# Residual and bias additions on VectorE instead of GpSimd, and a re-laid order of steps around the mixer

**Profile.** One profiled execution on the slowest core, in us unless ns is written; L12 is line 12 of the kernel. 1 busy time (PEld: TensorE's weight loads), 2 busy tenths in 40 slices (PEclk: granted clock), 3 DMA queues, 4 the chain that ended last, 5 costly groups with the idle time before them and its releaser, 6 DMA issues.

```text
span 250.4 us, 6238 instructions; the slowest of 8 cores (247.2 to 250.4 us)
## 1 busy us (share of the span) xinstructions
PE 228.6 (91%) x2557; PEld 168.4 (67%) x2567; DVE 186.6 (75%) x392; ACT 123.2 (49%) x267; POOL 74.7 (30%) x80
## 2 busy tenths in 40 slices
PE   8589999975969699999999999999999899999994
PEld 3235444663558466899958766665546599999994
DVE  0845999998967999995569989889828477359621
ACT  2107799712295936752043846677573275015400
POOL 4268343000000111830114565505592520032000
PEclk9999999999799999999999999999999999999999
DMA  5999600000040018500000000000000000000011
GB/s 159 305 323 335 238 6 1 5 5 3 3 168 8 1 27 270 208 0 3 0 1 3 3 0 3 0 3 0 3 3 0 1 3 0 3 0 0 4 42 42
DMA packets 3388, 13.64 MB, mean 54 GB/s; under 512 B 384, under 2 KB 800, under 8 KB 2720
## 3 DMA queue, kind: packets, MB, share of 16 engines
q1 hardware_dynamic: 3360, 13.25, 15.9%
HBM read 12.72 MB, written 0.52 MB: 53 GB/s over the span
## 4 chain that ended last, share of the span: by engine, by line
PE 59%; DVE 26%; issue 5%; ACT 4%; POOL 3%; DMA 2%; SPq 0%; DVEq 0%; ACTq 0%; POOLq 0%
PE ring L1601 14%; PE ring L1584 12%; PE attn_out L1803 4%; PE ring L1569 3%; DVE stats L1037 3%; PE ring L1754 3%; PE ring L1723 3%; PE ring L1778 3%; PE ring L1708 2%; PE attn_out L1870 2%; DMA cols_ident_twiddles<-in_tables 2%; DVE v_ones L1301 2%; PE ring L1641 2%; PE ring L1736 2%; PE ring L1513 2%
## 5 line engine op out<-in xcount | busy, mean ns | idle before, releaser
L662 POOL TENSOR_TENSOR rstd<-rstd,minus_half 128x2 f32<-128x2 f32 (+1 forms) x12 | 9.4, 781 | 100.0 <-DVE rstd L1043 80.9
L1870 PE MATMUL attn_out<-zeros 128*128 128x512 bf16 x89 | 24.3, 412 | 2.5 <-DVE zeros L1028 1.2
L1241 DVE TENSOR_REDUCE maxes<-ring 128x2 f32<-128x512 f32 (+4 forms) x35 | 24.5, 758 | 1.8 <-PE ring L1736 1.8
L1358 DVE TENSOR_TENSOR hidden_low<-decay_blocks,hidden_high 128x512 fp32r<-128x512 f32 x24 | 19.4, 807 | 0.8
L880 ACT ACTIVATE decay_blocks<-ring,up_bias 128x256 f32<-128x256 f32 x32 | 13.4, 471 | 13.1 <-PE ring L1584 13.1
L1601 PE MATMUL ring<-w_down,hidden_high 128*128 128x256 f32 x64 | 18.2, 284 | 0.0
L1601 PE MATMUL ring<-w_down_low,hidden_high 128*128 128x256 f32 x64 | 18.1, 283 | 0.0
L1601 PE MATMUL ring<-w_down,hidden_low 128*128 128x256 f32 x64 | 18.1, 283 | 0.0
L1584 PE MATMUL ring<-z_t_low,w_up 128*128 128x256 f32 x64 | 17.9, 280 | 0.0
L1870 PEld LDWEIGHTS attn_out<-zeros 128*128 128x128 bf16 x99 | 9.5, 103 | 12.3 <-issue 3.5
L1356 DVE CAST hidden_high<-decay_blocks 128x512 fp32r<-128x512 f32 x24 | 10.8, 450 | 6.1 <-ACT decay_blocks L880 6.1
(11 more groups left out here) (220 smaller groups left out, 667.9 us busy)
## 6 DMA issues: line engine op xcount, KB each, us to landing
w_mlp<-in_wm SPq DMA_DIRECT2D x2, 1024.0 KB, 9.0
w_mlp<-in_w_exp_t SPq DMA_DIRECT2D x1, 1028.0 KB, 12.2
v_ones<-in_w_con SPq DMA_DIRECT2D x1, 1024.0 KB, 14.9
w_attention<-in_w_attn SPq DMA_DIRECT2D x1, 1024.0 KB, 5.6
w_mlp<-in_low_up SPq DMA_DIRECT2D x1, 1016.0 KB, 10.1
w_attention<-in_low_down SPq DMA_DIRECT2D x1, 1016.0 KB, 20.4
x_in<-in_x SPq DMA_DIRECT2D x1, 512.0 KB, 4.5
w_k<-in_wk SPq DMA_DIRECT2D x1, 512.0 KB, 16.3
```

The source lines that it names most:

```text
L1241: nc.vector.tensor_reduce(maxes[:, t % 2, qt, MAX_ROW[gs[0]]:MAX_ROW[gs[-1]] + 1:step], src, AX_X, ALU.max).then_inc(*one(maxs))
L1358: nc.vector.tensor_tensor(low, src, high.bitcast(F32), ALU.subtract).then_inc(*one(hidden_low))
L1870: mm(obank[0], zeros[:, 0:P], zeros[:, :], start=True, stop=True)
```

**Timings so far.**

| | before |
|---|---|
| time, median of 3 runs | 253.07 us (251.65 to 254.59) |
| the profiled execution: time, span of its slowest core | 252.2 us, 250.4 us |
| TensorE products busy | 228.6 us (91%) |
| VectorE busy | 186.6 us (75%) |
| ScalarE busy | 123.2 us (49%) |
| GpSimd busy | 74.7 us (30%) |
| chain that ended last | TensorE 59%, VectorE 26%, issue 5%, ScalarE 4%, GpSimd 3%, DMA 2% |
| GpSimd: `xbf` at 101.64 us | 2.81 us |
| GpSimd: the two of `xbm` from 199.41 us | 2.53 us together |
| GpSimd: `xbg` at 223.99 us | 2.40 us |

**Task.**

```python
x = x + _L0_attn_a_ref(_layernorm(x), ...)   # the mixer: r, k, v, decay and gate from token-shifted blends,
                                             # a scan over time, a norm, a gate, an output projection
x = x + _L0_ffn_ref(_layernorm(x), ...)      # feed-forward (F): 256 -> 1024, butterflies, gelu, 1024 -> 256
x = x + _L0_attn_b_ref(_layernorm(x), ...)   # attention of 16 heads, and an MLP (M)
x = x + _L0_ffn_ref(_layernorm(x), ...)      # the last block (G): the feed-forward again, same weights
```

```python
def _L0_ffn_ref(x, ...):
    h = jnp.einsum('bsd,dh->bsh', x, W_exp) + b_exp
    h = butterfly(h, up_weights, D_HIDDEN)
    h = jax.nn.gelu(h + up_bias, approximate=False)
    h = butterfly(h, down_weights, D_HIDDEN)
    y = jnp.einsum('bsh,hd->bsd', h, W_con) + b_con
    return y + down_bias

# end of _L0_attn_b_ref
    x = x + attn_out
    h = _layer_norm(x, ln2_g, ln2_b)
    h = jax.nn.gelu(h @ W1 + b1, approximate=False) @ W2 + b2
    return x + h
```

**Modification.** The steps `xbf`, `xbm` and `xbg` are done by VectorE with the same operations, instead of GpSimd. In the list, `A(5,0)` goes behind the next two `warm(2)`, `hu(1,5)` and `hu(1,6)`; `xbf` goes from behind `hd(2,7)` to behind `up(F,1,1)`. `up(F,0,0)` is written in another part of the list but keeps its order, and START is only wrapped otherwise. Nothing else is changed; `xbo` stays on GpSimd.

```diff
 MIXER = """
-    v(0,0) A(2,0) hu(1,3) v(0,1) A(2,1) hu(1,4) v(1,0) A(3,0) A(3,1) warm(2) v(1,1) A(4,0) warm(2) A(4,1) A(5,0)
-    warm(2) warm(2) hu(1,5) hu(1,6) A(5,1) hu(1,7) ga(0) ga(1) A(6,0) A(6,1) place A(6,2) warm(2) warm(2) A(6,3)
+    v(0,0) A(2,0) hu(1,3) v(0,1) A(2,1) hu(1,4) v(1,0) A(3,0) A(3,1) warm(2) v(1,1) A(4,0) warm(2) A(4,1)
+    warm(2) warm(2) hu(1,5) hu(1,6) A(5,0) A(5,1) hu(1,7) ga(0) ga(1) A(6,0) A(6,1) place A(6,2) warm(2) warm(2)
...
-    hd(2,6) norm(F,1) hd(2,7) xbf clear_maxes selections
+    biases hd(2,6) norm(F,1) hd(2,7) clear_maxes selections up(F,0,0)
 """
 FFN = """
-    up(F,0,0) up(F,0,1) zt(F,1) fin(0) fin(1) up(F,0,2) up(F,0,3) up(F,1,0) clear_values up(F,1,1) up(F,1,2)
+    up(F,0,1) zt(F,1) fin(0) fin(1) up(F,0,2) up(F,0,3) up(F,1,0) clear_values up(F,1,1) xbf up(F,1,2) up(F,1,3)
...
@@ block.gpsimd
-                elif kind == "xbf":
-                    pool.wait_ge(bias_f_ready.h, 1)
-                    pool.wait_ge(*after(z_ready["F"], NT))
-                    plus(xa[:, :, :], xa[:, :, :], bias_f).then_inc(*one(xbf_ready))
...
-                elif kind == "xbm":
-                    pool.wait_ge(*after(z_ready["M"], NT))
-                    pool.wait_ge(*after(xs_step, 1))
-                    ts = slice(2 * at[0], 2 * at[0] + 2)
-                    nc.gpsimd.tensor_tensor(xb[:, ts, :], x[:, ts, :], xb[:, ts, :], ALU.add).then_inc(*one(xbm_ready))
-                elif kind == "xbg":
-                    pool.wait_ge(*after(m_ready, 2))
-                    plus(xb[:, :, :], x[:, :, :], bias_f).then_inc(*one(xbg_ready))
...
@@ block.vector
+            def plus(out_, a_, bias):
+                return nc.vector.tensor_tensor(out_, a_, bias[:, :].unsqueeze(1).to_broadcast([P, NT, D]),
+                                               ALU.add)
...
+                elif kind == "xbf":
+                    dve.wait_ge(bias_f_ready.h, 1)
+                    dve.wait_ge(*after(z_ready["F"], NT))
+                    plus(xa[:, :, :], xa[:, :, :], bias_f).then_inc(*one(xbf_ready))
+                elif kind == "xbm":
+                    dve.wait_ge(*after(z_ready["M"], NT))
+                    dve.wait_ge(*after(xs_step, 1))
+                    ts = slice(2 * at[0], 2 * at[0] + 2)
+                    nc.vector.tensor_tensor(xb[:, ts, :], x[:, ts, :], xb[:, ts, :], ALU.add).then_inc(*one(xbm_ready))
+                elif kind == "xbg":
+                    dve.wait_ge(*after(m_ready, 2))
+                    plus(xb[:, :, :], x[:, :, :], bias_f).then_inc(*one(xbg_ready))
```

More of the change, by code:

```diff
@@ L95 @@
     warm(18) norm(A,0) norm(A,1) zt(A,0) zt(A,1) warm(5) mix0(0) mix0(1) low(up,0) low(up,1) low(up,2) low(up,3)
[L96 to L99, removed]
@@ L100 @@
-    hd(1,6) hd(1,7) mix(3,1) x5(0,1) mix(4,1) blend(3,1) hu(0,0) w(1) x5(3,1) x5(4,1) blend(4,1) hu(0,1) hu(0,2)
-    w(2) k(3,0) k(3,1) w(3) tree r(0) r(1) hu(0,3) hu(0,4) r(2) hu(0,5) hu(0,6) A(0,0) hu(0,7) A(1,0) hu(1,0)
-    r(3) A(0,1) hu(1,1) A(1,1) hu(1,2)
+    low(up,4) low(up,5) xl(0) x5(1,0) x5(2,0) x5(1,1) x5(2,1) blend(1,0) mix(1,0) xl(1) blend(1,1) mix(1,1)
+    warm(4) fin(2) blend(2,0) mix(2,0) blend(2,1) mix(2,1) hd(0,0) hd(0,1) fin(3) blend(0,0) hd(0,2) hd(0,3)
+    x5(0,0) wa x5(3,0) x5(4,0) mix(0,0) hd(0,4) hd(0,5) hd(0,6) hd(0,7) k(0,0) k(0,1) mix(3,0) blend(3,0)
@@ L103 @@
+    hd(1,0) hd(1,1) hd(1,2) k(1,0) k(1,1) blend(4,0) mix(4,0) hd(1,3) hd(1,4) hd(1,5) w(0) mix(0,1) k(2,0)
+    k(2,1) blend(0,1) hd(1,6) hd(1,7) mix(3,1) x5(0,1) mix(4,1) blend(3,1) hu(0,0) w(1) x5(3,1) x5(4,1)
+    blend(4,1) hu(0,1) hu(0,2) w(2) k(3,0) k(3,1) w(3) tree r(0) r(1) hu(0,3) hu(0,4) r(2) hu(0,5) hu(0,6)
+    A(0,0) hu(0,7) A(1,0) hu(1,0) r(3) A(0,1) hu(1,1) A(1,1) hu(1,2)
 """
 MIXER = """
-    v(0,0) A(2,0) hu(1,3) v(0,1) A(2,1) hu(1,4) v(1,0) A(3,0) A(3,1) warm(2) v(1,1) A(4,0) warm(2) A(4,1) A(5,0)
@@ L106 @@
-    warm(2) warm(2) hu(1,5) hu(1,6) A(5,1) hu(1,7) ga(0) ga(1) A(6,0) A(6,1) place A(6,2) warm(2) warm(2) A(6,3)
-    A(7,0) A(7,1) A(7,2) A(7,3) hu(2,0) low(down,0) hu(2,1) kt(0) kt(1) kt(2) kt(3) s(0) hu(2,2) s(1) hu(2,3)
-    s(2) hu(2,4) hu(2,5) o(0) o(1) norm(N,0) hu(2,6) hu(2,7) norm(N,1) low(down,1) g gates upb warm(6)
+    v(0,0) A(2,0) hu(1,3) v(0,1) A(2,1) hu(1,4) v(1,0) A(3,0) A(3,1) warm(2) v(1,1) A(4,0) warm(2) A(4,1)
+    warm(2) warm(2) hu(1,5) hu(1,6) A(5,0) A(5,1) hu(1,7) ga(0) ga(1) A(6,0) A(6,1) place A(6,2) warm(2) warm(2)
@@ L109 @@
+    A(6,3) A(7,0) A(7,1) A(7,2) A(7,3) hu(2,0) low(down,0) hu(2,1) kt(0) kt(1) kt(2) kt(3) s(0) hu(2,2) s(1)
+    hu(2,3) s(2) hu(2,4) hu(2,5) o(0) o(1) norm(N,0) hu(2,6) hu(2,7) norm(N,1) low(down,1) g gates upb warm(6)
     low(down,2) rows low(down,3) ogt(0) tw(0) low(down,4) hd(2,0) ogt(1) low(down,5) back(0) tw(1) tw(2) ao(0)
-    ao(1) tw(3) warm(13) norm(F,0) hd(2,1) hd(2,2) hd(2,3) hd(2,4) hd(2,5) zt(F,0) warm(4) back(1) table(gelu) biases
-    hd(2,6) norm(F,1) hd(2,7) xbf clear_maxes selections
+    ao(1) tw(3) warm(13) norm(F,0) hd(2,1) hd(2,2) hd(2,3) hd(2,4) hd(2,5) zt(F,0) warm(4) back(1) table(gelu)
@@ L112 @@
+    biases hd(2,6) norm(F,1) hd(2,7) clear_maxes selections up(F,0,0)
 """
 FFN = """
-    up(F,0,0) up(F,0,1) zt(F,1) fin(0) fin(1) up(F,0,2) up(F,0,3) up(F,1,0) clear_values up(F,1,1) up(F,1,2)
-    up(F,1,3) dn(F,0,0) dn(F,0,1) dn(F,0,2) dn(F,0,3) norm(B,0) dn(F,1,0) dn(F,1,1) z(0) dn(F,1,2) zt(B,0)
-    dn(F,1,3) proj(0,0,0) norm(B,1) table(exp) proj(0,1,0) warm(8) rot(0,0,low) rot(0,1,low) zt(B,1) warm(5)
-    fold(0,0,low) fold(0,1,low) split(0,0,low) split(0,1,low)
+    up(F,0,1) zt(F,1) fin(0) fin(1) up(F,0,2) up(F,0,3) up(F,1,0) clear_values up(F,1,1) xbf up(F,1,2) up(F,1,3)
@@ L118 @@
+    dn(F,0,0) dn(F,0,1) dn(F,0,2) dn(F,0,3) norm(B,0) dn(F,1,0) dn(F,1,1) z(0) dn(F,1,2) zt(B,0) dn(F,1,3)
+    proj(0,0,0) norm(B,1) table(exp) proj(0,1,0) warm(8) rot(0,0,low) rot(0,1,low) zt(B,1) warm(5) fold(0,0,low)
+    fold(0,1,low) split(0,0,low) split(0,1,low)
 """
```

**Forecast.** The prediction took the chain to run through a gapless TensorE in the feed-forward and through single waits in the mixer. Additions 0, A(5,0) 1.0 us: 253.07 - 1.0 = 252.1 us; it predicted 252.0 us, 249.8 to 253.6.

**Outcome.** The kernel now needs 0.89% more time.

The changed kernel takes 256.17 us (median; 255.24 us the lowest) against 253.33 us for the kernel before in the same runs: a ratio of 1.0089, 95% interval 1.0054 to 1.0124, or 2.3 us slower. Some executions ran with a lower TensorE clock on a whole die and took up to 275.6 us; ratios leave them out, and the experiment with three warm-ups has only two others, so no ratio.

The account below looks back on a forecast made before the run.

Parts of the forecast that it names:

- moving A(5,0): Mixer: warm-ups ahead of A(5,0) fall into its wait; A(5,1) starts about 1.1 us earlier, nearly all reaching the end.
- the sum of the additions: Feed-forward, MLP and last block: three additions moved from GpSimd to VectorE together change the time by 0, within 0.2 us.
- The early start: Mixer: A(5,1) and the ScalarE copies following it in the chain start about 1.1 us earlier.
- its slower case: Last block's 1.22 us addition delays a split and normalization TensorE awaits, and the mixer's 1.81 us wait moves: about 254.3 us.
- the 1.0 us of the sum: Whole kernel: 0 from the three additions and 1.0 us gained in the mixer by moving A(5,0).

**Why the prediction was wrong.**

The prediction put the three additions at 0, within 0.2 us, and 1.0 us gained at moving A(5,0), one of the mixer's score products, and so 252.0 us, 249.8 to 253.6. The kernel took 256.17 us. The step that failed is the sum of the additions: taking the feed-forward's addition off GpSimd cost 2.1 us of waiting on every core, and 1.68 us more at the lower clock on six of the eight.

- **The main cause, missing from the sum: what the moved addition left behind in GpSimd's queue.** The prediction looked at the feed-forward's addition where it goes and where VectorE was held beside it, and found both off the chain. It did not ask what GpSimd does next once it is gone. The addition waited for the end of the normalization, and the clearing of the maxima and two copies stood behind it. Without it they start at 100.84 us, into that normalization: two VectorE operations of 0.74 us take 2.05, the weight stage behind them 1.25 instead of 0.48, and TensorE's weight products start 2.1 us later on every core. With the addition still on GpSimd, and only its place swapped with the clearing and the copies, the kernel before lost no less (257.14 us, 1.0137 of before). With the whole change in place and the clearing made to wait for the normalization as the addition had, it took 252.77 us, 0.9967 of before: the collision was worth the whole loss.
- **The second part of the cause: the clock.** The prediction took TensorE to run without a gap through the feed-forward, which was right for the kernel before; the change itself opened a gap. TensorE was busy for 0.85 of 2 us, the granted clock fell to 0.50 (1.2 GHz) in the weight products behind it, and these took 5.03 instead of 3.35 us on six of eight cores. Three warm-ups in the gap kept the clock at 1.00 and the products at 3.35 us on all cores, with the 2.1 us of waiting still there; that execution took 254.81 us.
- **The additions themselves cost nothing on VectorE, as forecast.** From the first up-projection of the last block to the last product it was 24.17 us before and 24.07 after; for the MLP, 24.30 and 24.29. The feed-forward's split that GpSimd's addition had held for 2.73 us takes 0.69, with no gain.
- **Moving A(5,0) gained less than forecast, and not in the way described.** The prediction let 1.1 us of warm-ups fall into a wait of 1.81 us and had nearly all of it reach the end. By the counts of the trace, that wait came after 40 and not after eight of the 64 products of A(5,0), where the program waits on no semaphore. The early start came: the first of ScalarE's copies behind the next level's products starts 1.0 to 1.7 us earlier in the four kernels with the move than in the two without it. The step that failed is that it is kept: by the first key transpose 0.3 us is left on the mean of the cores with A(5,0) moved alone, and nothing in the changed kernel. The wait is one for instructions, so it did not vanish behind the warm-ups but came back 127 products later in pieces: in the changed kernel 1.05 us inside the products of level 5 and 1.53 us inside level 6. The prediction had named that shift in its slower case, with another cost beside it; the shift alone did not make anything slower. By whole executions, A(5,0) moved alone measured 0.9973 of before (0.9951 to 0.9995), that is 0.7 us between 0.1 and 1.2. Part of it may be the clock, which fell in this stretch on four of eight cores in the two kernels without the move and on none in the four with it; no run separates the two.

With the collision taken away, the whole change gains 0.8 us (0.9967 x 253.78 = 252.9 us), near the 1.0 us of the sum. That is in part luck, as the gain of A(5,0) did not come about as argued. What the sum lacked is the queue that the moved operation came from.

**What to carry to other kernels.**

When an operation leaves an in-order queue, look at what stood behind it and what it was waiting for: its wait was also the wait of everything after it, and the operations that now start earlier may collide with the chain. Give such operations a wait of their own, so that they fall beside work that nobody waits for. A stretch in which TensorE never waits should be read as a state to keep, since a gap there can cost its own length and then the clock behind it.

**What the runs showed of the hardware.**

- GpSimd's clearing and copies alone, without any two-input operation, hold VectorE: 0.74 us of normalizing took 2.05 beside them in two kernels, and a hidden split of 0.42 + 0.69 us took 0.98 + 1.40 in the kernel with the clearing made to wait. Statistics were not held: two took 0.75 us beside GpSimd's addition in the kernel before and 0.75 us without it after. The Trainium skill (GPSIMD Engine Reference, 1. Specifications) says that GpSimd shares its SBUF interfaces with VectorE and contends with VectorE instructions in a 2-port mode or with two SBUF inputs; the held weight stage, with two such inputs, agrees. The normalizing operations and the cast read one tensor each; whether they ran in a 2-port mode no run here shows.
- It works in the other direction too. In the changed kernel a GpSimd step on 128x2 elements, 0.82 us in the same place before, took 1.61 us beside VectorE's addition of 1.22 us.
- In the mixer, the stops of TensorE lie 126 to 127 small products apart (or twice that, where one of them does not show), and end 3.4 to 4.2 us after the last one ended (59.32, 63.26 and 67.36 us in the changed kernel), also inside a group of products that waits for nothing. Rearranging the steps between two stops moves the wait. On the slowest cores, each one longer than 0.3 us ends 1.25 to 1.53 us after a transfer of 16 KiB on the instruction queue ended (in the changed kernel at 57.93, 61.84 and 65.89 us), so these are waits for instructions. The Trainium skill (Runtime: NRT & Kernel Launch, Instruction fetch mechanics) says that an engine's instructions arrive in blocks of 16 KiB, 256 instructions; with a weight load and a multiplication to each product that makes 128 products, an estimate, and the trace agrees. The Trainium skill calls the cost of such a block mostly hidden; here stops of 0.78 to 1.81 us stand in the chain or just beside it, and the measurement decides.
